# Adding x to both residuals by a unit-matrix product on TensorE, in a kernel with a key-lookup expert layer, a cumulative mixer and a second expert layer

## What was changed

For both expert layers TensorE adds one product of the unit matrix `ident` with the tile of x to the sum in `acc`; ScalarE then copies the sum over x and GpSimd's addition is gone. The factor 0.5 moves into the two weights `upw` and `wdn`, which ScalarE halves once at the start. For the mixer TensorE adds the same product to `o`, ScalarE copies it over x, and VectorE's addition is gone.

```diff
             def mix_out(m):
                 pe.wait_ge(h_d, m + 1)
+                pe.wait_ge(xs_d, TPB * m + TPB)
                 o = empty("o", m)
                 for t in range(TPB):
                     tok = slice(t * P, (t + 1) * P)
-                    mm = pe.matmul(o[:, tok], s_gate[:, tok], w_o[:], start=True, stop=True)
+                    pe.matmul(o[:, tok], s_gate[:, tok], w_o[:], start=True, stop=False)
+                    mm = pe.matmul(o[:, tok], ident[:], x_all[:, m * TPB + t, :], start=False, stop=True)
                 mm.then_inc(o_mm, 1)
...
             def experts_up(n, t, odd):
                 if t == 0:
-                    wait(pe, acc_out, n)
+                    wait(pe, res_d, n)
...
                 for a in range(NA):
                     pe.matmul(acc[:, t, :], sg[:, t % 2, a, :], upw[:, a, :], start=(a == 0), stop=False)
+                pe.matmul(acc[:, t, :], ident[:], x_all[:, order[n][1] * TPB + t, :], start=False, stop=False)
...
+                    pe.wait_ge(w_half, 2)
...
             def take_turned(m, odd):
                 act.wait_ge(xt_d, m + 1)
                 act.copy(xs[:, odd, 0, :], bank("turn", m)).then_inc(xcp_d, 1)
-                wait(act, res_d, m - 2)
                 act.copy(x_t[:], bank("turn", m)).then_inc(xcp_d, 1)
...
                 act.wait_ge(up_mm, 4 * n + 4)
-                act.wait_ge(xlo_d, min(n + 3, SLOTS))
-                act.activation(tail[:], flat(acc[:]), ACT.Copy, scale=0.5).then_inc(acc_out, 1)
+                act.copy(flat(x_all[:, rows_of(order[n][1]), :]), flat(acc[:])).then_inc(res_d, 1)
...
+            def take_mix(m):
+                act.wait_ge(o_mm, m + 1)
+                act.copy(flat(x_all[:, rows_of(m), :]), bank("o", m)).then_inc(mix_d, 1)
...
+                    act.wait_ge(w_late, 16 * 5)
+                    act.activation(upw[:], upw[:], ACT.Copy, scale=0.5).then_inc(w_half, 1)
+                    act.activation(wdn[:], wdn[:], ACT.Copy, scale=0.5).then_inc(w_half, 1)
...
                     act.activation(table_one[:], ones[:, 0:1], ACT.Silu)
+                for m in mixed(n, 4):
+                    take_mix(m)
                 for seq in totalled(n):
                     take_offset(seq)
...
-            def residual(n):
-                pool.wait_ge(acc_out, n + 1)
-                xv = x_all[:, rows_of(order[n][1]), :]
-                pool.tensor_tensor(xv, xv, by_tile(tail[:]), ALU.add).then_inc(res_d, 1)
...
-            def mix_residual(m):
-                dve.wait_ge(o_mm, m + 1)
-                dve.wait_ge(xs_d, TPB * m + TPB)
-                xv = x_all[:, rows_of(m), :]
-                dve.tensor_tensor(xv, xv, by_tile(bank("o", m)), ALU.add).then_inc(mix_d, 1)
```

More of the change, by code:

```diff
@@ L178, in emit @@
         up_mm = sem("up_mm")
-        acc_out = sem("acc_out")
+        w_half = sem("w_half")
         res_d = sem("res_d")
@@ L363, in emit @@
         picked = pair[:].rearrange("p m c -> p (m c)")[:, 0:2 * TPB * H * K].rearrange("p (s m k) -> p s m k", s=2, k=K)
-        tail = x_t
         bclamp = bits[:].rearrange("p r c -> p (r c)").bitcast(F32)
@@ L917, in divisors @@
                                    ALU.add).then_inc(share_d, 1)
-            def residual(n):
-                pool.wait_ge(acc_out, n + 1)
-                xv = x_all[:, rows_of(order[n][1]), :]
-                pool.tensor_tensor(xv, xv, by_tile(tail[:]), ALU.add).then_inc(res_d, 1)
             def body(n, cur, nxt, second, odd):
-                if n >= 1:
-                    pool.wait_ge(hot_d, 4 * n + 2)
-                    residual(n - 1)
                 if cur:
@@ L957, in _ @@
             schedule(body)
-            residual(SLOTS - 1)
         @block.vector
@@ L1244, in body @@
                     weigh(n, 3, 0)
-                for m in mixed(n, 4):
-                    mix_residual(m)
                 if nxt:
```

## The computation

```python
def ffn(z):                       # product-key experts and a dense MLP
    q = z @ w_queries.T           # 4 heads, two halves
    sx, ix = top_k(sim_x, 8); sy, iy = top_k(sim_y, 8)
    scores, idx = top 8 of the 64 sums sx + sy
    ew = silu(z . down_embed[idx]) * softmax(scores)
    return silu(z @ w_gate.T) * (z @ w_up.T) @ w_down.T + sum(ew * up_embed[idx])

def mix(z):                       # runs over the 1,024 rows of a sequence
    q, k, v = split(rms_norm(z) @ w_qkv.T)
    y = sigmoid(rms(q)) * cumsum(exp(rms(k)) * v) / (cumsum(exp(rms(k))) + 1e-6)
    u, g = split(y @ w_swiglu.T)
    return z + (u * silu(g)) @ w_out.T

x = x + 0.5 * ffn(layernorm(x))
x = x + mix(layernorm(x))
x = x + 0.5 * ffn(layernorm(x))
```

## Baseline

| | before |
|---|---|
| median of 3 runs | 1621.17 us (1618.44 to 1621.31) |
| the profiled execution: its own time | 1620.48 us |
| its span | 1618.7 us |
| PE (matmuls) busy | 1502.7 us, 93% |
| DVE busy | 1556.8 us, 96% |
| ACT busy | 1088.4 us, 67% |
| POOL busy | 417.2 us, 26% |
| DVE waiting for gates (PE) | 26.1 us |
| granted TensorE clock, mean | 0.989 |

### One profiled run, no edit

How to read it: one execution, slowest core, us unless ns; L and a number is a source line. 1 busy time by engine, 2 the same in 40 slices (tenths; PEclk the granted TensorE clock), 3 DMA queues, 4 the chain that set the end, 5 groups by cost and what they waited for, 6 DMA issues and landing times. The chain is left out here.

```text
span 1618.7 us, 53235 instructions
## 1 busy us (share of the span) xinstructions
PE 1502.7 (93%) x20960; PEld 1325.7 (82%) x20960; DVE 1556.8 (96%) x5996; ACT 1088.4 (67%) x2964; POOL 417.2 (26%) x359
## 2 busy tenths in 40 slices
PE   2999999999999999999999999999999998989997
PEld 1788888988888888888788888788887887878887
DVE  5999999999999999999999999999999999999994
ACT  5567867766876678676758766686777755555641
POOL 3011223323222421243213324212422142211001
PEclk8999999999999999999999999999999999999999
DMA  5111101111101111011110111101111001111011
GB/s 182 28 28 28 28 4 27 29 28 28 28 2 28 28 35 28 2 35 28 34 28 4 33 28 34 28 5 32 28 34 34 22 15 34 34 35 34 12 29 37
DMA packets 26154, 48.51 MB, mean 30 GB/s; under 512 B 4528, under 2 KB 5680, under 8 KB 25776
## 3 DMA queue, kind: packets, MB, share of 16 engines
q1 hardware_dynamic: 25904, 45.11, 10.7%
HBM read 7.34 MB, written 4.19 MB: 7 GB/s over the span
## 5 line engine op out<-in xcount | busy, mean ns | idle before, releaser
L522 PE MATMUL acc<-upw,sg 128*128 128x128 f32 x4096 | 484.6, 277 | 0.0
L522 PEld LDWEIGHTS acc<-upw,sg 128*128 128x128 f32 x4096 | 470.0, 192 | 2.6
L604 ACT ACTIVATE sg<-stream 128x512 f32<-128x512 f32 x512 | 305.9, 598 | 171.5 <-PE stream L489 147.0
L487 PE MATMUL stream<-xs,down 128*128 128x128 f16 x2048 | 353.6, 220 | 36.7 <-ACT flipped L751 15.5
L488 PE MATMUL stream<-xs,down 128*128 128x128 f16 x2048 | 353.2, 220 | 0.0
L489 PE MATMUL stream<-xs,down 128*128 128x128 f16 x2048 | 353.1, 220 | 0.0
L1138 DVE TENSOR_TENSOR sg<-sg,gate 128x1024 f32<-128x1024 f32 x256 | 304.8, 1206 | 26.1 <-PE gate L511 26.1
L511 PEld LDWEIGHTS gate<-vbd,hot_b 128*128 128x128 f16 x8192 | 258.8, 99 | 63.0 <-DMA vbd<-vw 43.9
L511 PE MATMUL gate<-vbd,hot_b 128*128 128x64 f16 x8192 | 270.0, 194 | 37.0 <-DMA vbd<-vw 27.1
L1128 DVE TENSOR_TENSOR hot_b<-iota_b,b 128x4096 f16<-128x4096 f16 x128 | 301.2, 2373 | 0.0
L487 PEld LDWEIGHTS stream<-xs,down 128*128 128x128 f16 x2048 | 201.7, 98 | 56.8 <-ACT flipped L751 22.3
(11 more groups left out here) (141 smaller groups left out, 2626.6 us busy)
## 6 DMA issues: line engine op xcount, KB each, us to landing
vbd<-vw SPq DMA_DIRECT2D x128, 192.0 KB, 3.6
vbd<-vw SPq DMA_DIRECT2D x128, 64.0 KB, 2.0
out<-x_all SPq DMA_DIRECT2D x16, 256.0 KB, 2.1
x_all<-x SPq DMA_DIRECT2D x1, 3584.0 KB, 12.6
sg<-down_t SPq DMA_DIRECT2D x1, 1024.0 KB, 6.7
x_all<-x SPq DMA_DIRECT2D x1, 512.0 KB, 3.5
sg<-w_gu_t SPq DMA_DIRECT2D x1, 256.0 KB, 4.3
w_qkv<-w_qkv_t SPq DMA_DIRECT2D x1, 192.0 KB, 3.8
```

What stands on the lines that cost most here:

```text
L487: pe.matmul(o, down[:, 0, e], xs[:, odd, 0, tok], start=True, stop=False)
L522: pe.matmul(acc[:, t, :], sg[:, t % 2, a, :], upw[:, a, :], start=(a == 0), stop=False)
L604: act.activation(sg[:, t % 2, 4 * j:4 * j + 4, :].rearrange("p a t -> p (a t)"), bank(f"down {t}", m, j), ACT.Silu).then_inc(dn_out, 1)
```

## Forecast, written ahead of the run

VectorE was taken to set the pace (busy 99.08 of 100 us in mid-run), TensorE following closely (95.01). The sum was 1621.2 - 9.4 - 1.3 + 5 + 0.9 = 1616.4 us, predicted as 1616.5, range 1608 to 1628.

## Measured

Change in run time: +0.34%.

The changed kernel is slower: 1626.24 us (median of 7 runs, 1624.24 to 1627.28) against 1620.72 us for the kernel before beside it. The ratio is 1.0034, with a 95% interval of 1.0022 to 1.0045, so the loss of 5.5 us is small, but clear of the noise. The profiled executions differ by 6.6 us in their spans (1625.3 against 1618.7).

A forecast was written before the change was run, and what follows sets the result against it.

The forecast's parts named there:

- The step that failed: TensorE's waits for VectorE's addition to free the bank, 22.3 us, should go almost wholly, through a 0.6 us ScalarE copy.
- VectorE's 9.4 us: Mixer's end: 16 additions leave VectorE, next instruction 0.59 us after one, so 9.4 us off the engine setting the pace.
- gave 5 us back: In slots before a gate wait TensorE is later, so VectorE waits longer there: 5 us of the 9.4 lost.
- The price of a product: On TensorE, 192 added unit-matrix products at 0.23 us each: 29 us in expert sums, 15 us at mixers' ends.
- two slots of three: Some 22 us of products beyond the vanished bank waits must fit TensorE's idle share of about 5%; claimed fitting there.
- The two ends: Start: halving weights hides behind VectorE's work. End: GpSimd's last addition saves 1.3 us, the last four tiles add 0.9 us.
- -1.3 + 0.9 us: At the end: GpSimd's last addition goes, 1.3 us less; TensorE sets the time, last four tiles add 0.9 us.
- The strongest way to a slower kernel: Added products stand on the path to the gates, bank waits move to ScalarE: about 1628 us; slower by over 0.2%: 0.24.
- 15 us for half of the products: In the slower case, half of the 29 us of products in the expert sums shows: 15 us added.
- 3 us for the bank waits: In the slower case, TensorE's bank waits only move to ScalarE: 3 us added.

## Afterwards

### Why the prediction was wrong

I forecast 1616.5 us; it was 1626.24 us, against 1620.72 for the kernel before. The direction was wrong: faster by 4 us was forecast, slower by 5.5 us was measured. The range, 1608 to 1628, held the time only near its upper end.

**The main cause.** Count a slot from VectorE's first gate product to that of the next slot. Between slots 8 and 24 three kinds of slot repeat: kind A, in which a mixer's first stage, another's exponentials and another's last stage meet (51.95 us before the change), kind B with exponentials and a last stage (47.21 us), and kind C with no last stage (50.96 us). In kind A ScalarE works 13 us without a pause (the last down products, normalised rows, two table loads, exponentials) and then makes the copy that gives a PSUM bank back to TensorE. That chain, TensorE to ScalarE to TensorE, sets such a slot, and both parts of the change lengthen it: unit-matrix products stand on TensorE ahead of the stretch (it begins 0.44 us later), and the new copy over x stands in it (0.47 us). Kind A went from 51.95 to 52.85 us, which is 5.4 us over its six slots (4.2 us as they ran, since one of them held a stretch at the lower clock in the kernel before), while the others got 0.1 us shorter. With some of ScalarE's exponentials left out and every added product kept, kind A took 52.00 us, and the changed kernel and the one before were level (with that relief in both, ratios of 0.9983 and 0.9982 to the kernel before as it is, against 1.0034 without it). The chain accounts for kind A; half of the 6.6 us between the profiled executions lies elsewhere, as the last paragraph of this section says.

**The step that failed.** I took it that TensorE's 22.3 us of waits for VectorE's addition would "go almost wholly, since ScalarE has the time for a 0.6 us copy there". ScalarE was busy 67% of the run, but in kind A it had no time at all. The ten waits of 1.2 to 1.4 us outside kind A did go, 13.0 us. The six of 1.56 us in kind A, 9.3 us, came back as 11.0 us of waits for ScalarE's copy, 1.83 us each. The sum of the forecast had no term for this chain, neither for the copy in ScalarE's stretch nor for the products ahead of it, and it cost 0.90 us a slot. The trace of the kernel before had it: 1.0 us after TensorE had gone on from VectorE's addition, it stopped again for 0.22 us, for ScalarE's copy of z. The first wait hid most of the second.

**VectorE's 9.4 us.** The forecast took 9.4 us off the engine that sets the pace and gave 5 us back. VectorE's busy time even fell by 16.2 us. But its waits grew by more: for the gates from 26.1 to 39.9 us, for ScalarE's copy `a` from 1.4 to 10.3 us. In kind A the gain of 0.6 us is a longer wait outright: the wait for the gates at the end of such a slot went from 0.79 to 2.80 us. In kind B the addition's removal is worth 0.80 us a slot with the mixer's part of the change alone (46.41 us), and with no added products in the changed kernel the slot took 46.18 us. With both parts it took 47.09 us. There TensorE has no wait left (1.34 us in such a slot before), ScalarE waits for its products, and VectorE waits 0.75 us for ScalarE's copy `a`. The gain stayed only near the end, in two slots with 0.5 and 0.6 us.

**The price of a product.** I forecast 0.23 us, 44 us in all. The price stands: in the timeline of the changed kernel a product's two passes together take 0.22 to 0.23 us in the run of passes, and TensorE's busy time rose by 36.4 us. I also took it that what the vanished waits don't pay for fits into TensorE's idle time in two slots of three. That was right for kind C, which is 0.1 us shorter. It was wrong for kind B, where the idle time was used up, and wrong for kind A by the products' position: two of them ahead of ScalarE's stretch cost their full 0.44 us, although TensorE idles 1.8 us later in the same slot.

**The two ends.** The start was right: halving the weights cost next to nothing (slot 0 begins at 60.26 us in place of 60.17). At the end I summed -1.3 + 0.9 us, and the stretch from the start of slot 29 on became 0.27 us shorter.

**The strongest way to a slower kernel.** This was named with 1628 us and came close in its number: added products on the path to the gates, and bank waits that only move to ScalarE. Its terms did not come out as priced, 15 us for half of the products and 3 us for the bank waits, so the nearness of the sum is in part luck. I gave it too little weight, for I priced it as an even share of the products and didn't look for the slots in which ScalarE is late.

**What stays open.** Of the 6.6 us between the profiled executions, slots 8 to 24 hold 3.2 us and the slots that come once 3.3 us. Slots 2, 5 and 28 are 5.5 us longer together, and slot 1 is 1.5 us shorter. In these slots the clock fell in one kernel and not in the other, or for longer, so part of their difference is the clock; slot 11 of the kernel before, with such a stretch, took 1.2 us more than the other five of kind A. Slot 4 is 0.7 us longer with the clock at 1.00 in both. I didn't separate the clock from the chain by a run. Slots 2 and 5 of the changed kernel also hold VectorE's two longest waits for the copy `a`, 1.9 and 2.1 us. ScalarE's relief took 2.1 us off slot 5 and 0.6 us off slot 2 of the changed kernel, so the chain may have a share in them; but in slot 5, where that wait went away, the time at the lower clock halved as well, and in slot 2 the wait stayed.

### What to carry to other kernels

Before a job goes to an engine with a low share of busy time, look at that engine in the very slots where the job will stand, and follow it back to its last pause: a mean of 67% held a stretch of 13 us with none. When a wait ends, look at what the waiting engine stops for next; a short wait right behind a long one is the next limit, and moving the first to that limit's engine makes it later. Two parts of a change that each lose little, or even gain, can draw on one piece of slack and lose more once they come together, so time them together.

### What the runs showed of the hardware

A longer wait of TensorE costs more than itself when the clock falls with it. In the changed kernel without the 192 products, products at 1.2 GHz stood behind a wait of 2.95 us (granted clock 0.66 over the 5 us around, 128x512 products of 0.63 us in place of 0.38). At all six waits of this length in the same place of their slots, a stretch at the lower clock began within 1 us of the wait's end. In the changed kernel itself, waits of 1.83 us in the same six places left the clock at 1.00. In the kernel before, one of the six waits of 1.56 us was followed by the lower clock too, in slot 11 (53.16 us in place of 51.95), so the length of the wait alone does not say it. The kernel without the 192 products was level with the kernel before (ratio 0.9999) for that reason among others.

The `hot_b` products of VectorE (128x4096, float16) got faster without being touched: 2318 ns on average in place of 2373, 7 us in all, when GpSimd lost its 32 additions. The runs bear this out: every kernel without these additions has 2317 to 2322 ns, and every one with them 2360 to 2382 ns. But none of the 32 additions lay beside a `hot_b` product. They worked through where the rest of GpSimd's work fell: 31 of the 128 products overlapped a GpSimd operation in the kernel before and 18 in the changed one, while all others took 2.28 us in both. In the kernel before one took 2.79 us beside a GpSimd operation that took 3.33 us in place of 1.27, by the timelines of VectorE and GpSimd:

```profile
857.72 2.79 DVE L1128 TENSOR_TENSOR hot_b<-iota_b,b 128x4096 f16<-128x4096 f16 x1
```

```profile
857.08 1.28 POOL L915 TENSOR_TENSOR wkv<-wkv,q_exp 128x512 f32<-128x512 f32 x1
858.31 3.33 POOL L916 TENSOR_TENSOR wkv<-wkv,offset 128x512 f32<-128x512 f32 x1
```

That is how it looks when two engines keep each other waiting: `hot_b` took 2.15 us from the end of GpSimd's L915 on, and L916 took 1.13 us from the end of `hot_b` on. The Trainium skill, "SBUF — State Buffer", section "SBUF: two separate sides", says that VectorE and GpSimd share a pair of ports that one of them holds for a whole instruction, and that a VectorE operation with two inputs in SBUF takes part in it against a GpSimd operation that reads SBUF. These rows agree with it.

Each switch of ScalarE's table took 1.28 us, and the next instruction started right behind it (the load at 779.75 us, the next at 781.04). The Trainium skill, "ScalarE: Activation LUTs", section "What ACT_TABLE_LOAD costs", gives 1283 ns for the load, which agrees, and 1.38 us more for a drain, which no row here shows.
